# Four blocks on 8 cores: bias products inside the loop, an earlier range flag, and the branch sides of TensorE exchanged

## Chip, cores and metric

The kernel runs on one Trainium2 chip (trn2), as the same program on 8 cores. Each core computes the keys and values of all 2048 tokens and the output of its own 256. The metric is the device time of the slowest core in microseconds (us). Engines: TensorE (PE), VectorE (DVE), ScalarE (ACT), GpSimd (POOL) and SyncE (SP), whose queue issues the DMAs.

## The reference, cut to what matters here

```python
# first block, x is (1, 2048, 128), 16 heads of 8; scale = 128 ** -0.5
q, k, v = (split_heads(x @ W) for W in (Wq, Wk, Wv))
attn = softmax(einsum('bhqd,bhkd->bhqk', q, k) * scale)
bias = rel_table[clip(r[None, :] - r[:, None] + (s - 1), 0, 2 * s - 2)]   # (s, s, h)
bias = bias.reshape(-1).reshape(h, s, s)
out = einsum('bhqk,bhkd->bhqd', attn + bias[None], v)
out = layernorm(out) * gamma + beta
# then: attention with latent keys and a gated mixture of 8 experts, windowed
# attention with rotary positions, and a quantised feed-forward layer
```

The kernel normalises x first, and each block is added to the stream with normalisations around it. The bias stands outside the softmax, so its product with v is computed apart from the attention.

## The kernel before

Tokens lie in 16 tiles of 128 (`C`), in four quarters of 512 (`NQ`, `BANK`). The accumulator memory has eight banks.

**The start.** ACT and DVE normalise x, PE turns it (`turn_x`) and projects keys and queries (`project`) into banks 4 to 7. ACT splits each product into a main part (`split_main`, L1060), DVE takes the low part (L1414) and squares the main part (L1415), in `low_and_squares`, and PE sums the squares by head (`key_norms`, then the `qn` products). DVE takes the maxima of four key banks (L1422), PE turns the bound (L551), and DVE writes the flag `wide` (L1455): only if it is set, scores may leave the safe range of an exponential without shift, and a general side of the program is run. In these data it is not set. PE then makes the values' products (`values_of`, L540), which ACT copies to `V` and DVE spreads into `VAUG` (`spread_values`, L1446), and the bias products of `V` with the table in `tableW` (L565, L568), which ACT takes to `BT` (L1089).

**SP** stores the key parts and the first quarter of query parts, loads the first two heads (`load_heads`, L383 and L384), stores the other query parts (L362), waits for `s_wide`, loads the flag and branches. `loop_loads` issues the quantised weights (L428, semaphore `s_q8`) ahead of head 2, and then each head i when the scores of head i - 2 are made (`f_st`); from head 4 on, two of 16 weight loads (L435) follow each head.

**The loop** (`main_loop`) has 64 passes (4 query quarters of 16 heads), each of 4 steps u. In a step PE makes two pairs of score products (`scores`, L585), ACT takes the exponential of each pair (L1111) and PE multiplies with the values (`values`, L621). Three heads make a run; at its end DVE copies the sum (L1514), PE turns it (`turn_sum`, L629), DVE divides. Banks 0 to 5 hold scores, 6 and 7 hold sums by turns; `CARRY_BANK` is the one free in a run, in which items of the next block are made ahead (`carried`). `bias_step` 1 and 2 stand at u = 3 and 6. Behind the loop PE makes the latent scores (L748, L749) while DVE finishes the last quarter (`finish_group`); at t = 7 PE turns its tokens (L641). Near the end a second, smaller branch skips the general side of the windowed attention.

**The branch on PE** is written as

```python
            too_wide = pe.value_load(wide[0:1, 0:1], min_val=0, max_val=1)
            with pe.If(too_wide):
...
                main_loop(general_scores_of, lambda s, j: 2 * s + j // 2 + C // 2 * (j % 2))
            with pe.Else():
                main_loop(scores, lambda s, j: STEPS * j + s)
```

so the instructions of the general side stand ahead of those of the safe side. Loops are unrolled.

Of the kernel before, what the change touches and what calls it, by code (L numbers as in the profile page):

```python
# [41 lines left out]
BIAS_STEPS = (3, 6)  # L42
# [72 lines left out]
def four_blocks(nc, out, x, w0, rows_in, part_ofin, wt_in, wproj_in, ws_in, ew_in, ebias, fc1_q, fc1_scales, fc2_q, fc2_scales,  # L115
                table, ident_c, flip_c, heads_c, fold_c, order_c, cos_c, sin_c, masks_c, near_c):
    ctx = ExitStack()
    with ctx:
# [61 lines left out]
        kmaxes = sb("kmaxes", [P, NQ])  # L180
        kmax = sb("kmax", [P, 1])
        umax = sb("umax", [P, 1])
        top1 = sb("top1", [1, 1])
        wide = sb("wide", [1, 1], I32)
        row_max = sb("row_max", [P, C])
# [27 lines left out]
        tableW = ring[:, 2:4, :].rearrange("p a b -> p (a b)").rearrange("p (t h) -> p t h", h=H0)  # L213
# [56 lines left out]
        s_main, s_low, s_square, s_warm = sem("main_part_ready"), sem("low_part_ready"), sem("squares_ready"), sem("warm_operand_ready")  # L270
        s_vaug, s_bias, s_biast = sem("values_spread"), sem("bias_products"), sem("bias_products_taken")
        s_scr, s_rest = sem("parts_stored"), sem("later_query_parts_stored")
        s_kmax, s_umax, s_wide = sem("key_norm_max"), sem("bound_max"), sem("range_checked")
# [35 lines left out]
        for name, k in [("x", 4), ("kn", 4), ("v", 4), ("x2", 1), ("gate", 1 + NE), ("xw", 1), ("vw", 1), ("h", 1), ("f", 4), ("end", 0)]:  # L309
            A_at[name] = n  # L310
            n += k
        n = 0
        for name, k in [("k", 4), ("q", 4), ("qn", 1), ("flag", 1), ("proj", 1), ("logits", 1), ("moe", 2 * (1 + NE)), ("wqk", 4), ("z", 1), ("end", 0)]:
            D_at[name] = n
            n += k
# [26 lines left out]

        block = ctx.enter_context(nc.Block())
# [3 lines left out]
        def _(sp):  # L347
# [5 lines left out]
            sp.dma_start(tableW, table).then_inc(s_tab, 16)  # L353
# [3 lines left out]
            def store_parts(k, q, done):  # L357

                at = slice(BANK * q, BANK * (q + 1))
                for n, (part, ready) in enumerate(((main_part[k], s_main), (low_part[k], s_low))):  # L360
                    sp.wait_ge(ready, NQ * k + q + 1)
                    sp.dma_start(q_parts[:, :, n, at] if k else k_parts[:, q, n], part[:, at]).then_inc(done, 16)  # L362
# [49 lines left out]
            def loop_loads(load):  # L412

                for i in range(2, PASSES):
# [9 lines left out]
                    if i == 2:  # L424
# [5 lines left out]
                    sp.wait_ge(f_st, 2 * STEPS * (i - 1))  # L430
                    load(i)

                    if 4 <= i < 12:
                        for n in range(2 * (i - 4), 2 * (i - 4) + 2):
                            sp.dma_start(*weights[n]).then_inc(s_w, 16)  # L435

            with sp.If(too_wide):

                sp.wait_ge(s_rest, 16 * 2 * (NQ - 1))
                sp.wait_ge(s_bias, 1)  # L440
# [29 lines left out]
        def _(pe):  # L470
# [66 lines left out]
            def values_of(g):  # L537
                bk = fill_a(A_at["v"] + g)
                for c in range(4):
                    last = T_.matmul(bk[:, P * c:P * (c + 1)], XT[:, P * (4 * g + c):P * (4 * g + c + 1)], W0[:, 2, :], start=True, stop=True)  # L540
                last.then_inc(s_fa, 1)
# [7 lines left out]
            pe.wait_ge(s_umax, 1)  # L549

            T_.matmul(fill_d(D_at["flag"])[0:1, 0:P], umax[:, :], ident[:, :], start=True, stop=True).then_inc(s_fd, 1)  # L551

            pe.wait_ge(s_da, A_at["v"])
            for g in range(4):
                values_of(g)

            pe.wait_ge(s_tab, 32)
            pe.wait_ge(s_const, 32)  # L560
            pe.wait_ge(s_dd, D_at["qn"])
            pe.wait_ge(s_da, A_at["x2"])
# [3 lines left out]
            for n in range(C):  # L566
                part = banks[32 * (n % 4):32 * (n % 4) + 32, 7, :]
                last = T_.matmul(part[:, 2 * P:2 * P + E], tableW[:, 2 * P - 1:2 * P, n].to_broadcast([P, 32]), V[:, n, :], start=(n < 4), stop=(n >= C - 4))  # L568
            last.then_inc(s_bias, 1)
# [36 lines left out]
            def values(u, tile_of):  # L606
# [4 lines left out]
                if s == 0 and k == 0 and r == 1:  # L611

                    pe.wait_ge(s_biast, 3)
# [53 lines left out]
            def bias_step(n):  # L667
                pe.wait_ge(s_biast, n)
                if n == 1:

                    T_.matmul(banks[:, 7, 0:E], fold[:, 0:1].to_broadcast([P, P]), BT[:, 2 * P:2 * P + E], start=True, stop=True)
                    T_.matmul(banks[:, 7, E:E + 2 * D0], BT[:, P:2 * P], fold[:, 16:32], start=True, stop=True)
                    T_.matmul(banks[:, 7, E + 2 * D0:E + 3 * D0], BT[:, 0:P], fold[:, 24:32], start=True, stop=True).then_inc(s_bias, 1)
                else:

                    for g in range(NQ):
                        at = banks[:, 7, 3 * D0 * g:3 * D0 * (g + 1)]
# [5 lines left out]
            def main_loop(scores, tile_of):  # L683
# [5 lines left out]
                for m in range(4):  # L689
                    scores_of(m)  # L690
                for u in range(STEPS * PASSES + 1):
# [4 lines left out]
                    if u in BIAS_STEPS:  # L696
                        bias_step(1 + BIAS_STEPS.index(u))
# [3 lines left out]
                    step = u - STEPS * (i - i % H0 % RUN)  # L701
                    if step in carried.get(r, {}):
# [35 lines left out]
            with pe.Else():  # L738
                main_loop(scores, lambda s, j: STEPS * j + s)
# [285 lines left out]
        def _(act):  # L1025
# [52 lines left out]

            def take_values(g):
                take(A_at["v"] + g, V[:, 4 * g:4 * g + 4, :].rearrange("p c e -> p (c e)"), bank_a(A_at["v"] + g))  # L1080
# [7 lines left out]
            act.wait_ge(s_bias, 1)  # L1088
            A.activation(BT[:, :], banks[:, 7, 0:2 * P + E], ACT.Copy).then_inc(s_biast, 1)  # L1089

            def take_bias(n):
                act.wait_ge(s_bias, n + 1)
                if n == 1:
# [746 lines left out]
```

## Time and profile before

| | |
|---|---|
| Median of 3 runs | 681.13 us (680.16 to 681.17) |
| The profiled execution | 679.99 us |
| Its span on the slowest core (core 2) | 678.2 us (673.5 to 678.2 over the cores) |
| Instructions | 11326 |
| Busy in the span | PE 622.3, ACT 535.7, DVE 262.4, POOL 15.6 us |
| Mean granted clock of PE, core 2 | 0.974 |

The span runs from a core's first to its last instruction, the profiled time is that of the whole launch. Busy time says how long an engine had an instruction under way, not whether the end depended on it. "issue" is idle time for which the profile shows nothing that the engine waited for. Jumps, flag loads and waits are not shown as work.

### The profile page before, as it was taken

The numbers are of one execution on the slowest core, as the hardware profiler recorded it, in microseconds if no ns is written. First come the engines' busy times: TensorE is split into PE (matmuls) and PEld (weight loads), VectorE is DVE, ScalarE is ACT, GpSimd is POOL, SyncE is SP. The second block draws the span as 40 slices with busy tenths as digits, with TensorE's granted clock in tenths as the row PEclk, the third lists the DMA queues.
The fourth block names the chain that finished last, engine by engine and source line by source line (L and its number), as shares of the span: only waits on it lengthen the run. The fifth ranks groups of instructions, "written<-read, shape, count | busy, mean of one in ns | idle before, by whom it ended". The sixth has DMA issues, their size and how long they took to land.

```text
span 678.2 us, 11326 instructions; the slowest of 8 cores (673.5 to 678.2 us)
## 1 busy us (share of the span) xinstructions
PE 622.3 (92%) x4520; PEld 225.5 (33%) x4524; DVE 262.4 (39%) x838; ACT 535.7 (79%) x635; POOL 15.6 (2%) x17
## 2 busy tenths in 40 slices
PE   2659999999999999999999999999999999889956
PEld 1232322333323232332333333233323344365433
DVE  5721001100373433228321215832213577477262
ACT  3328989999999999999999999999999644122423
POOL 3110000000000000000000000000000000000200
PEclk9887989999999999999999999999999999989989
DMA  7671354422212322122112212212221000000000
GB/s 225 201 164 42 79 159 131 119 71 75 80 64 63 87 74 83 63 65 92 63 63 85 72 63 80 76 62 68 87 64 63 2 2 1 0 1 1 1 4 9
DMA packets 25788, 47.59 MB, mean 70 GB/s; under 512 B 2848, under 2 KB 5152, under 8 KB 25600
## 3 DMA queue, kind: packets, MB, share of 16 engines
q1 hardware_dynamic: 25440, 46.51, 23.1%
q8 instruction: 40, 0.66, 0.4%
q10 hardware_dynamic: 288, 0.26, 0.1%
q14 instruction: 20, 0.16, 0.1%
HBM read 42.24 MB, written 4.52 MB: 69 GB/s over the span
## 4 chain that ended last, share of the span: by engine, by line
PE 80%; DVE 11%; issue 4%; ACT 3%; DMA 2%; SPq 0%; DVEq 0%
PE banks L621 37%; PE banks L585 25%; PE banks L658 2%; PE banks L629 2%; ACT ring L1111 2%; DMA head_q<-q_parts 1%; PE banks L895 1%; PE banks L491 1%; DVE stats L1240 1%; DVE XF L1623 1%; PE banks L756 1%; PE banks L650 1%; PE banks L540 1%; DMA ident<-in_ident 1%; PE banks L748 1%
## 5 line engine op out<-in xcount | busy, mean ns | idle before, releaser
L1111 ACT ACTIVATE ring<-banks 128x1024 f32<-128x1024 f32 x512 | 470.9, 1150 | 14.6 <-PE banks L585 14.5
L621 PE MATMUL banks<-ring,VAUG 128*32 128x512 f32 x2048 | 276.2, 611 | 0.2 <-ACT ring L1111 0.2
L585 PE MATMUL banks<-head_q,head_k 32*128 32x512 f32 x1024 | 197.6, 500 | 10.4 <-issue 7.1
L585 PEld LDWEIGHTS banks<-head_q,head_k 32*128 32x128 f32 x1024 | 85.2, 183 | 213.1 <-ACT ring L1111 179.4
L1514 DVE COPY acc_sb<-banks 128x512 f32<-128x512 f32 x24 | 16.6, 691 | 143.5 <-PE banks L621 143.4
L621 PEld LDWEIGHTS banks<-ring,VAUG 128*32 128x32 f32 x2048 | 40.7, 109 | 64.3 <-issue 62.0
L1378 DVE TENSOR_REDUCE group_max<-banks 128x1 f32<-128x512 f32 x36 | 24.9, 692 | 66.2 <-PE banks L658 66.2
L1517 DVE TENSOR_REDUCE added<-banks 128x108 f32<-128x432 f32 (+1 forms) x24 | 13.4, 558 | 79.5 <-PE banks L629 79.5
L1131 ACT ACTIVATE ring<-banks 128x640 f32<-128x640 f32 x32 | 20.8, 701 | 22.2 <-PE banks L749 22.2
L491 PE MATMUL banks<-QP,ident 128*128 128x512 bf16 x90 | 22.0, 400 | 3.8 <-issue 3.7
L1037 ACT ACTIVATE dev<-spread 128x4 f32<-128x4 f32 (+2 forms) x10 | 2.0, 203 | 23.7 <-DVE spread L1250 17.7
L748 PE MATMUL banks<-latent_q,QP 96*128 96x320 bf16 x64 | 18.2, 301 | 0.8 <-DVE latent_q L1537 0.5
L749 PE MATMUL banks<-latent_q,QP 99*128 99x320 bf16 x64 | 18.1, 300 | 0.0
L658 PE MATMUL banks<-QP,latent_q 96*128 96x512 bf16 x48 | 17.7, 388 | 0.0
L1225 POOL TENSOR_SCALAR ring<-ring,heads 128x256 f32<-128x256 f32 x4 | 4.0, 997 | 579.0 <-DVE ring L1648 578.7
L629 PEld LDWEIGHTS banks<-ident,acc_sb 128*128 128x128 f32 x96 | 10.1, 141 | 21.0 <-issue 18.4
L629 PE MATMUL banks<-ident,acc_sb 128*128 128x128 f32 x96 | 15.8, 287 | 0.8 <-DVE acc_sb L1514 0.8
L658 PEld LDWEIGHTS banks<-QP,latent_q 96*128 96x128 bf16 x48 | 4.4, 96 | 32.5 <-issue 30.2
L505 PE MATMUL banks<-ident,XN 128*128 128x128 f32 x16 | 4.1, 407 | 12.0 <-ACT XN L1049 12.0
L491 PEld LDWEIGHTS banks<-QP,ident 128*128 128x128 bf16 x94 | 9.5, 103 | 15.2 <-issue 6.3
L1140 ACT ACTIVATE XT<-banks 128x320 f32<-128x320 f32 x9 | 3.9, 435 | 11.0 <-PE banks L844 11.0
L756 PE MATMUL banks<-ring,VM 128*32 128x320 f32 x128 | 11.9, 444 | 0.0
(282 smaller groups left out, 472.4 us busy)
## 6 DMA issues: line engine op xcount, KB each, us to landing
head_k<-k_parts SPq DMA_DIRECT2D x64, 256.0 KB
head_q<-q_parts SPq DMA_DIRECT2D x64, 256.0 KB
ring<-in_table SPq DMA_DIRECT2D x1, 2048.0 KB, 12.5
eT<-in_ew SPq DMA_DIRECT2D x4, 384.0 KB, 6.0
X<-in_x SPq DMA_DIRECT2D x4, 256.0 KB, 6.3
k_parts<-KP SPq DMA_DIRECT2D x4, 256.0 KB, 3.0
k_parts<-XN SPq DMA_DIRECT2D x4, 256.0 KB, 3.3
q_parts<-QP SPq DMA_DIRECT2D x4, 256.0 KB, 8.0
```

Source lines behind the costliest of these rows:

```text
L491: T_.matmul(bk, ident16[:, :], QP[:, 2, 0:BANK], start=True, stop=True)
L585: last = T_.matmul(banks[:, 2 * (m % 3) + y, :], SK[b][rows_of, P * s:P * (s + 1)].bitcast(F32R), SQ[b][rows_of, :].bitcast(F32R), start=T ...
L621: last = T_.matmul(banks[32 * j:32 * (j + 1), 6 + r % 2, :], VAUG[:, tile_of(s, j), h // RUN, START[k]:START[k] + 32], ring[:, u % RING, B ...
L629: last = T_.transpose(banks[:, 6 + r % 2, P * n:P * (n + 1)], acc_sb[:, r % 2, P * n:P * (n + 1)], ident[:, :])
L658: last = T_.matmul(bk, SQ0[0:KN, h, P * t:P * (t + 1)], NK[0][0:KN, BANK * g:BANK * (g + 1)], start=True, stop=True)
L748: T_.matmul(bk, NK[0][0:KN, P * t:P * (t + 1)], SQ0[0:KN, 2 * pr + z, SEEN], start=True, stop=False)
L749: last = T_.matmul(bk, NK[1][0:KS, P * t:P * (t + 1)], SQ1[0:KS, 2 * pr + z, SEEN], start=False, stop=True)
L756: T_.matmul(banks[D2 * h:D2 * (h + 1), at, SEEN], VM[:, t, :], lprobs[:, t % RING, h, SEEN], start=(t == first), stop=(t == final))
L1111: A.activation(ring[:, u % RING, 2 * BANK * x_:2 * BANK * (x_ + 1)].rearrange("p (a n) -> p a n", a=2), banks[:, 2 * (m % 3):2 * (m % 3) + ...
L1131: A.activation(lprobs[:, t % RING, 2 * pr:2 * pr + 2, SEEN], banks[:, 2 * (m % 2):2 * (m % 2) + 2, SEEN], ACT.Exp, scale=float(D2) ** -0.5 ...
L1378: v.tensor_reduce(group_max[:, item[2], g:g + 1], bk, AX.X, ALU.max).then_inc(e_taken, 1)
L1514: v.tensor_copy(acc_sb[:, r % 2, :], bank).then_inc(f_copied, 1)
```

## The change

- PE projects the four query quarters in a row. POOL squares the four key quarters and the first query quarter, DVE the second, ACT the third and fourth. The key norms are made with 32 columns of weights in one bank, as the query norms. Two columns of maxima (`norm_tops`) are turned by PE, and DVE makes the bound by head and writes `narrow` and `wide`.
- The values' products of groups 0 and 1 stand between the norm products, those of 2 and 3 between the second and third score pair. ACT spreads groups 0 and 1, DVE 2 and 3, straight from the banks; POOL copies `V` back out of `VAUG` afterwards.
- The table is loaded in two parts into `eT` and `WT`. Weights start at head 7, when the bias products are made (`s_bias`); the quantised weights follow head 3.
- The bias products are made in steps 4 to 11 of run 1, in the carry bank, and the bias steps in steps 5 and 8 of run 2. DVE takes them (`take_bias`) and no longer ACT, ahead of the run's sum.
- On PE, `If(safe)` holds the loop; the general side is the `Else` behind it. SP's and DVE's branches stay as they were.

```diff
-BIAS_STEPS = (3, 6)
+BIAS_RUN, BIAS_FROM, BIAS_STEPS = 1, 4, (5, 8)
+BIAS_ROUNDS = tuple(((0, j),) for j in range(4)) + tuple(((kind, j), (kind, j + 1)) for kind in (1, 2) for j in (0, 2))
+TABLE_HEAD = 192
+FIRST_WEIGHTS = 7
...
-            sp.dma_start(tableW, table).then_inc(s_tab, 16)
+            sp.dma_start(flat_eT, table[:, 0:TABLE_HEAD].rearrange("p t h -> p (t h)")).then_inc(s_tab, 16)
+            sp.dma_start(flat_WT[:, 0:(2 * P - TABLE_HEAD) * H0], table[:, TABLE_HEAD:2 * P].rearrange("p t h -> p (t h)")).then_inc(s_tab, 16)
...
+        def value_bank(g):
+            return banks[:, (0, 1, 7, 6)[g], :]
+        def spread_values(copy, engine, g):
+            engine.wait_ge(s_vp, g + 1)
+            got = value_bank(g).rearrange("p (c h d) -> p c h d", c=4, d=D0)
+            for k in range(RUN):
+                n = len(range(k, H0, RUN))
+                last = copy(VAUG[:, 4 * g:4 * g + 4, 0:n, AT[k]:AT[k] + D0], got[:, :, k::RUN, :])
+            return last
...
-                    if i == 2:
+                    sp.wait_ge(f_st, 2 * STEPS * (i - 1))
+                    load(i)
+                    if i == 3:
...
+                    if i == FIRST_WEIGHTS:
+                        sp.wait_ge(s_bias, 1)
+                    if 0 <= i - FIRST_WEIGHTS < WEIGHT_LOADS // 2:
...
+            for q in range(NQ):
+                project("q", q, 0)
+            def values_of(g):
+                if g < 2:
+                    pe.wait_ge(s_da, g + 1)
+                if g == 3:
+                    pe.wait_ge(s_dd, D_at["proj"])
+                for c in range(4):
+                    last = T_.matmul(value_bank(g)[:, P * c:P * (c + 1)], XT[:, P * (4 * g + c):P * (4 * g + c + 1)], W0[:, 2, :], start=True, stop=True)
+                last.then_inc(s_vp, 1)
+            def norms_of(name, k):
+                bk = fill_d(D_at[name])
+                for q in range(NQ):
+                    last = T_.matmul(bk[32 * q:32 * (q + 1), :], heads16[:, 0:32], squares[:, NQ * k + q, :], start=True, stop=True)
+                last.then_inc(s_fd, 1)
             pe.wait_ge(s_i16, 1)
-            def key_norms(q):
-                bk = fill_a(A_at["kn"] + q)
-                pe.wait_ge(s_square, q + 1)
-                T_.matmul(bk, heads16[:, :], squares[:, q, :], start=True, stop=True).then_inc(s_fa, 1)
-            project("q", 0, 0)
-            for q in range(NQ):
-                if q + 1 < NQ:
-                    project("q", q + 1, 0)
-                key_norms(q)
...
-            bk = fill_d(D_at["qn"])
-            pe.wait_ge(s_square, 2 * NQ)
-            for q in range(NQ):
-                last = T_.matmul(bk[32 * q:32 * (q + 1), :], heads16[:, 0:32], squares[:, NQ + q, :], start=True, stop=True)
+            pe.wait_ge(s_sqp, NQ)
+            values_of(0)
+            norms_of("kn", 0)
+            pe.wait_ge(s_sqp, NQ + 1)
+            pe.wait_ge(s_sqd, 1)
+            pe.wait_ge(s_sqa, 2)
+            norms_of("qn", 1)
+            values_of(1)
+            pe.wait_ge(s_umax, 1)
...
+            bk = fill_d(D_at["flag"])
+            for z in range(2):
+                last = T_.matmul(bk[0:1, P * z:P * (z + 1)], norm_tops[:, z:z + 1], ident[:, :], start=True, stop=True)
...
-            for n in range(C):
-                part = banks[32 * (n % 4):32 * (n % 4) + 32, 7, :]
-                T_.matmul(part[:, 0:2 * P], V[:, n, E - 32:E], tableW[:, :, n], start=(n < 4), stop=(n >= C - 4))
...
-            pe.wait_ge(s_vaug, 4)
-            pe.wait_ge(s_biast, 1)
-            free_banks(A_at["x2"], D_at["proj"])
...
+                if m == 0:
+                    pe.wait_ge(s_va, 2)
+                if m == 1:
+                    pe.wait_ge(s_da, A_at["x2"])
+                if m == 2:
+                    pe.wait_ge(s_dd, D_at["proj"])
...
+                if u == 0:
+                    pe.wait_ge(s_vd, 2)
+                    pe.wait_ge(s_va, 2)
+                if s == 0 and k == 0 and r in (BIAS_RUN + 1, BIAS_RUN + 2):
+                    pe.wait_ge(s_biast, 1 if r == BIAS_RUN + 1 else 3)
...
+            def bias_product(j, bk):
+                if j == 0:
+                    pe.wait_ge(f_done, BIAS_RUN)
+                    pe.wait_ge(s_vback, 1)
+                    pe.wait_ge(s_tab, 48)
+                for kind, first in BIAS_ROUNDS[j]:
+                    for n in range(4 * first, 4 * first + 4):
+                        part = bk[32 * (n % 4):32 * (n % 4) + 32, :]
+                        if kind < 2:
+                            at, rel = ((slice(0, TABLE_HEAD), table_head), (slice(TABLE_HEAD, 2 * P), table_tail))[kind]
+                            T_.matmul(part[:, at], V[:, n, E - 32:E], rel[:, :, n], start=(n < 4), stop=(n >= C - 4))
+                        else:
+                            last = T_.matmul(part[:, 2 * P:2 * P + E], table_tail[:, 2 * P - 1 - TABLE_HEAD:2 * P - TABLE_HEAD, n].to_broadcast([P, 32]), V[:, n, :],
+                                             start=(n < 4), stop=(n >= C - 4))
+                if j == 7:
+                    last.then_inc(s_bias, 1)
...
-                for m in range(4):
+                for m in range(2):
+                    scores_of(m)
+                if first_values:
+                    values_of(2)
+                    values_of(3)
+                for m in range(2, 4):
...
+                    if r == BIAS_RUN and step >= BIAS_FROM:
+                        bias_product(step - BIAS_FROM, CARRY_BANK(r))
+                    if r == BIAS_RUN + 1 and step in BIAS_STEPS:
+                        bias_step(1 + BIAS_STEPS.index(step), CARRY_BANK(r))
...
-            too_wide = pe.value_load(wide[0:1, 0:1], min_val=0, max_val=1)
-            with pe.If(too_wide):
+            safe = pe.value_load(narrow[0:1, 0:1], min_val=0, max_val=1)
+            with pe.If(safe):
+                main_loop(scores, lambda s, j: STEPS * j + s, True)
+            with pe.Else():
+                values_of(2)
+                values_of(3)
+                pe.wait_ge(s_vd, 2)
+                pe.wait_ge(s_va, 2)
+                free_banks(A_at["x2"], D_at["proj"])
...
-            with pe.Else():
-                main_loop(scores, lambda s, j: STEPS * j + s)
...
+                if n >= NQ + 2:
+                    act.wait_ge(s_main, n + 1)
+                    A.activation(squares[:, n, :], main_part[1][:, BANK * (n - NQ):BANK * (n - NQ + 1)], ACT.Square).then_inc(s_sqa, 1)
+            act.wait_ge(s_zero, 1)
             for g in range(2):
-                take_values(g)
-            for g in range(2, 4):
-                take_values(g)
+                spread_values(A.copy, act, g).then_inc(s_va, 1)
...
+            for n in range(NQ + 1):
+                k, q = divmod(n, NQ)
+                col = slice(BANK * q, BANK * (q + 1))
+                pool.wait_ge(s_main, n + 1)
+                G.tensor_tensor(squares[:, n, :], main_part[k][:, col], main_part[k][:, col], ALU.mult).then_inc(s_sqp, 1)
+            pool.wait_ge(s_vd, 2)
+            pool.wait_ge(s_va, 2)
+            for k in range(RUN):
+                last = G.tensor_copy(V[:, :, :].rearrange("p c (h d) -> p c h d", d=D0)[:, :, k::RUN, :], VAUG[:, :, 0:len(range(k, H0, RUN)), AT[k]:AT[k] + D0])
+            last.then_inc(s_vback, 1)
...
+            for n in range(len(steps)):
+                low_part_of(n)
+                if n == NQ + 1:
+                    q1 = main_part[1][:, BANK:2 * BANK]
+                    v.tensor_tensor(squares[:, n, :], q1, q1, ALU.mult).then_inc(s_sqd, 1)
+            for z, name in enumerate(("kn", "qn")):
+                dve.wait_ge(s_fd, D_at[name] + 1)
+                v.tensor_reduce(norm_tops[:, z:z + 1], bank_d(D_at[name]), AX.X, ALU.max).then_inc(s_dd, 1)
+            dve.wait_ge(s_dd, D_at["flag"])
+            v.sem_inc(s_umax, 1)
+            dve.wait_ge(s_fd, D_at["flag"] + 1)
+            link(v.tensor_reduce(head_tops[:, :, :], bank_d(D_at["flag"])[0:1, 0:2 * P].rearrange("p (z y h) -> p z h y", z=2, h=32), AX.X, ALU.max))
             v.sem_inc(s_dd, 1)
-            v.tensor_tensor(umax[:, :], umax[:, :], kmax[:, :], ALU.mult).then_inc(s_umax, 1)
...
+            link(v.tensor_tensor(head_tops[:, 0, :], head_tops[:, 0, :], head_tops[:, 1, :], ALU.mult))
+            link(v.tensor_reduce(top1[:, :], head_tops[:, 0, :], AX.X, ALU.max))
+            v.tensor_scalar(narrow[:, :], top1[:, :], SAFE_SQUARE / BOUND, None, ALU.is_le)
+            v.tensor_scalar(wide[:, :], top1[:, :], SAFE_SQUARE / BOUND, None, ALU.is_gt).then_inc(s_wide, 1)
             dve.wait_ge(s_zero, 1)
-            spread_values(0)
-            dve.wait_ge(s_fd, D_at["flag"] + 1)
-            link(v.tensor_reduce(top1[:, :], bank_d(D_at["flag"])[0:1, 0:P], AX.X, ALU.max))
-            v.tensor_scalar(wide[:, :], top1[:, :], SAFE_SQUARE, None, ALU.is_gt).then_inc(s_wide, 1)
+            for g in range(2, 4):
+                spread_values(v.tensor_copy, dve, g).then_inc(s_vd, 1)
```

## Rows read from the trace of the kernel before

**Rows 1.** Page head and busy time of the engines.
```profile
span 678.2 us, 11326 instructions; the slowest of 8 cores (673.5 to 678.2 us)
...
PE 622.3 (92%) x4520; PEld 225.5 (33%) x4524; DVE 262.4 (39%) x838; ACT 535.7 (79%) x635; POOL 15.6 (2%) x17
```

**Rows 2.** Chain of waits, 0 to 110 us: start, length, what.
```profile
43.49 7.09 issue
...
85.59 7.60 DMA head_q<-q_parts
```

**Rows 3.** Timeline, 20 to 65 us: start, length, engine, line, operation, idle before.
```profile
23.85 0.68 DVE L1415 TENSOR_TENSOR ring<-QP 128x512 bf16<-128x512 f32 x1
...
32.51 5.49 PE L540 MATMUL banks<-W,XT 128*128 128x128 f32 x32
...
36.37 0.14 DVE L1455 TENSOR_SCALAR wide<-top 1x1 int32<-1x1 f32 x1
36.88 2.61 DVE L1446 COPY VAUG<-banks 128x192 f32<-128x192 f32 x9 [0.36 <-ACT V L1030]
...
38.77 3.84 PE L565 MATMUL banks<-ring,V 128*32 128x256 f32 x32 [0.78 <-ACT V L1030]
...
42.42 1.07 PE L568 MATMUL banks<-V,ring 128*32 128x128 f32 x32
...
43.56 0.49 ACT L1089 ACTIVATE BT<-banks 128x384 f32<-128x384 f32 x1 [3.42 <-PE banks L568]
...
50.58 1.22 PE L585 MATMUL banks<-head_q,head_k 32*128 32x512 f32 x6 [7.09 <-issue]
```

**Rows 4.** Timeline of SP's DMA issues, 28 to 52 us.
```profile
28.58 0.58 SPq L383 DMA_DIRECT2D head_k<-k_parts  x1
...
36.32 0.44 SPq L362 DMA_DIRECT2D q_parts<-O  x1
44.81 0.82 SPq L428 DMA_DIRECT2D KP<-in_fc_q  x2
```

**Rows 5.** Timeline of the loop: PE, 78 to 112 us, and ACT, 70 to 140 us.
```profile
84.47 0.51 PE L585 MATMUL banks<-head_q,head_k 32*128 32x512 f32 x4
...
85.90 0.72 PE L585 MATMUL banks<-head_q,head_k 32*128 32x512 f32 x4
...
98.20 42.27 ACT L1111 ACTIVATE ring<-banks 128x1024 f32<-128x1024 f32 x46 [0.19 <-PE banks L585]
```

**Rows 6.** Timeline of POOL, 0 to 640 us.
```profile
22.76 1.04 POOL L1209 CAST QP<-QP 128x512 bf16<-128x512 f32 x1 [15.43 <-ACT QP L1060]
...
47.14 1.80 POOL L1218 MEMSET QP<- 3x2048 bf16 x1 [21.20 <-DMA q_parts<-O]
627.66 4.27 POOL L1225 TENSOR_SCALAR ring<-ring,heads 128x256 f32<-128x256 f32 x4 [578.72 <-DVE ring L1648]
```

**Rows 7.** Timeline around the branch over the general window side, 650 to 680 us.
```profile
650.80 1.28 ACT L1041 ACT_TABLE_LOAD   x1 [0.32 <-issue]
...
656.04 0.97 PEld L936 LDWEIGHTS banks<-wproj,X 128*128 128x128 f32 x8 [2.48 <-issue]
...
660.37 0.13 PEld L491 LDWEIGHTS banks<-QP,ident 128*128 128x128 bf16 x2 [3.36 <-issue]
```

**Rows 8.** DMA totals of 30 to 32 and of 32 to 34 us.
```profile
DMA packets 192, 0.36 MB, mean 180 GB/s; under 512 B 16, under 2 KB 16, under 8 KB 192
...
DMA packets 229, 0.44 MB, mean 218 GB/s; under 512 B 16, under 2 KB 16, under 8 KB 229
```

**Rows 9.** Timeline of ACT, 60 to 78 us.
```profile
69.09 0.25 ACT L1099 ACTIVATE edge<-banks 128x96 f32<-128x96 f32 x1 [1.64 <-PE banks L679]
```

**Rows 10.** Busy time by stretch, PEclk the granted clock (1.00 is 2.4 GHz).
```profile
55.00:60.00 5.00, 5.00 (x28) 0.98 (x24) 0.00 (x1) 3.61 (x5) 0.00 (x0) 0.51 0.00 0
```

**Rows 11.** Timeline at the loop's end and in the latent part.
```profile
534.76 0.66 PE L629 MATMUL banks<-ident,acc_sb 128*128 128x128 f32 x4 [0.81 <-DVE acc_sb L1514]
...
553.56 0.63 PE L641 MATMUL banks<-ident,XN 128*128 128x128 f32 x4 [0.87 <-DVE XN L1278]
```

More of the change, by code:

```diff
@@ L308, in four_blocks @@
         n = 0
-        for name, k in [("x", 4), ("kn", 4), ("v", 4), ("x2", 1), ("gate", 1 + NE), ("xw", 1), ("vw", 1), ("h", 1), ("f", 4), ("end", 0)]:
+        for name, k in [("x", 4), ("x2", 1), ("gate", 1 + NE), ("xw", 1), ("vw", 1), ("h", 1), ("f", 4), ("end", 0)]:
             A_at[name] = n
@@ L312, in four_blocks @@
         n = 0
-        for name, k in [("k", 4), ("q", 4), ("qn", 1), ("flag", 1), ("proj", 1), ("logits", 1), ("moe", 2 * (1 + NE)), ("wqk", 4), ("z", 1), ("end", 0)]:
+        for name, k in [("k", 4), ("q", 4), ("kn", 1), ("qn", 1), ("flag", 1), ("proj", 1), ("logits", 1), ("moe", 2 * (1 + NE)), ("wqk", 4), ("z", 1), ("end", 0)]:
             D_at[name] = n
@@ L352, in _ @@
             sp.dma_start(flip[:, :, :], flip_c).then_inc(s_tab, 16)
-            sp.dma_start(tableW, table).then_inc(s_tab, 16)
+            sp.dma_start(flat_eT, table[:, 0:TABLE_HEAD].rearrange("p t h -> p (t h)")).then_inc(s_tab, 16)
+            sp.dma_start(flat_WT[:, 0:(2 * P - TABLE_HEAD) * H0], table[:, TABLE_HEAD:2 * P].rearrange("p t h -> p (t h)")).then_inc(s_tab, 16)
             def store_parts(k, q, done):
                 at = slice(BANK * q, BANK * (q + 1))
-                for n, (part, ready) in enumerate(((main_part[k], s_main), (low_part[k], s_low))):
+                for n, (part, ready) in enumerate(((main_part[k], s_main), (low_part[k], s_dd))):
                     sp.wait_ge(ready, NQ * k + q + 1)
@@ L428, in loop_loads @@
                             sp.dma_start(dst, src).then_inc(s_q8, 16)
[L430 to L434, printed above, removed]
+                    if i == FIRST_WEIGHTS:
+                        sp.wait_ge(s_bias, 1)
+                    if 0 <= i - FIRST_WEIGHTS < WEIGHT_LOADS // 2:
+                        for n in range(2 * (i - FIRST_WEIGHTS), 2 * (i - FIRST_WEIGHTS) + 2):
                             sp.dma_start(*weights[n]).then_inc(s_w, 16)
@@ L680, in bias_step, with main_loop @@
                     last.then_inc(s_bias, 1)
-            def main_loop(scores, tile_of):
+            def main_loop(scores, tile_of, first_values=False):
                 def scores_of(m):
@@ L1435, in _ @@
-            link(v.tensor_reduce(umax[:, :], bank_d(D_at["qn"]), AX.X, ALU.max))
-            v.sem_inc(s_dd, 1)
-            v.tensor_tensor(umax[:, :], umax[:, :], kmax[:, :], ALU.mult).then_inc(s_umax, 1)
-            def spread_values(g):
-                dve.wait_ge(s_da, A_at["v"] + g + 1)
-                got = bank_a(A_at["v"] + g).rearrange("p (c h d) -> p c h d", c=4, d=D0)
-                for k in range(RUN):
-                    n = len(range(k, H0, RUN))
-                    last = v.tensor_copy(VAUG[:, 4 * g:4 * g + 4, 0:n, AT[k]:AT[k] + D0], got[:, :, k::RUN, :])
-                last.then_inc(s_vaug, 1)
+                v.tensor_tensor(low_part[k][:, col].bitcast(F32R), bank_d(at + q), main_part[k][:, col], ALU.subtract).then_inc(s_dd, 1)
@@ L1456, in _ @@
             dve.wait_ge(s_wide, 1)
-            v.sem_inc(s_dd, 1)
-            for g in range(1, 4):
-                spread_values(g)
             too_wide = dve.value_load(wide[0:1, 0:1], min_val=0, max_val=1)
@@ L1493, in _, with take_bias @@
             v.tensor_tensor(W2[:, :, :], W2[:, :, :], W2s[:, :, :], ALU.mult).then_inc(s_deq, 1)
+            def take_bias(n, bk):
+                dve.wait_ge(s_bias, n + 1)
+                if n == 0:
+                    v.tensor_copy(BT[:, :], bk[:, 0:2 * P + E]).then_inc(s_biast, 1)
+                elif n == 1:
+                    v.tensor_copy(base[:, 0, :], bk[:, 0:E])
+                    v.tensor_copy(corr[:, 0:3, :].rearrange("p a d -> p (a d)"), bk[:, E:E + 3 * D0])
+                    v.tensor_copy(corr[:, 3:5, :].rearrange("p a d -> p (a d)"), bk[:, E:E + 2 * D0])
+                    v.tensor_copy(corr[:, 5, :], bk[:, E + D0:E + 2 * D0]).then_inc(s_biast, 1)
+                else:
+                    v.tensor_copy(edge[:, :, :].rearrange("p g d -> p (g d)"), bk[:, 0:NQ * 3 * D0]).then_inc(s_biast, 1)
             dve.wait_ge(s_rest, 16 * 2 * (NQ - 1))
```

98 lines of the change are left out of this document (26 added, 72 removed).

## Prediction

> **What bounds the kernel now.** I read first the page head [rows 1]: TensorE (PE) is busy for 92% of the span, and its profiled execution took 679.99 us, 1.8 more than its span. A share like that says nothing about single stages, so I went on to the chain of waits. It has one large piece that is no work at all: 7.09 us of "issue" from 43.49 us on [rows 2]. Then the time order around it [rows 3]. The reader is to see four things there: DVE makes eight squares of 0.68 us each in the same queue as the low parts; the flag `wide` is only written at 36.37; the values' products (5.49 us) and the bias products (3.84 and 1.07 us) follow on PE; and after ACT has taken them (43.56 + 0.49 = 44.05) the first score product stands at 50.58, although nothing is computed in between. PE there loads the flag and jumps over the general side into the loop, so 50.58 - 44.05 = 6.5 us are the flag load and the jump. SP does the same at 36.76 and issues again at 44.81 [rows 4], 8.1 us later. Last I looked at the loop itself [rows 5]. ACT's exponentials run without a gap (46 in 42.27 us, 0.92 each, so 1.84 us for a step u), and PE waits for ACT: between the score products of two steps lie 1.43 us when PE is behind (84.47 to 85.90), so PE has 1.84 - 1.43 = 0.41 us of slack in a step. The loop is ACT's, what counts is when it starts and what stalls it.
>
> **The start.** Without PE's key norms between the query projections and without squares in DVE's queue, the low parts follow ACT's splits. The fourth query quarter is split at about 25.6 (ACT has one square more in between, 0.6 us by its copies) and its low part is ready at 26.3. POOL makes five squares of 512 columns. No POOL product of two tensors is in the trace; a cast of 512 columns took 1.04 us, a product with a column 4.27/4 = 1.07 us for 256 columns [rows 6]. Bounds: 1.04 and, twice the latter, 2.1 us. I take 1.6; the fifth, the first query quarter, is then done at about 25.5 to 27.5. By the Trainium skill (GPSIMD Engine Reference, section 3.1) a two-input product costs about 2.6 cycles an element, an estimate of 1.1 us for 512, in which case POOL would never be the last. Query norms then end at about 27.5, DVE's two maxima at 28.5, the flag product at 29.3, and the small DVE chain of five (0.14 to 0.3 us each) at 30.6. So `wide` and `narrow` are ready 5.8 us earlier than the old 36.37 + 0.14. With a flag load like that of ACT, which passes load and a short jump in 0.32 us [rows 7], PE is at its first score at 31. Falling through costs nothing beyond that; the upper bound is that of a jump, 6.5 us.
>
> Now something else is last: the first two heads. SP issues them from 28.58 on [rows 4], a few tenths earlier after the change; a head is 0.5 MB (two tiles of 128 by 512 words), and 0.36 MB came in from 30 to 32 us and 0.44 in the next two [rows 8], so head 0 is there at about 32.6 to 33. The flag is thus hidden under this load by 2 us, and so is POOL up to its upper bound. ACT spreads two groups of values (at about 29.5), loads its table and is ready at 31. First score: 33.0 instead of 50.58, **-17.6 us**. If nothing but the flag's fall-through went wrong it would be 37.5.
>
> **What comes back on PE.** Two of four groups of value products now stand between score pairs 1 and 2: half of 5.49 is **+2.7**. DVE's spread of the last group (2.61/3 = 0.87, [rows 3]) lies beside score pairs 2 and 3. The bias products, 3.84 + 1.07 less their overlap = 4.7 us, go into eight neighbouring steps of run 1; eight times 0.41 of slack hides 3.3, **+1.4** (bounds: 0 if PE is ahead far enough, 4.7 if nothing is hidden). The splitting of the first kind into 192 and 64 columns adds 16 pairs of instructions with the same columns, inside these bounds. The two later bias steps are the same PE instructions in run 2 instead of run 0, and their stall of ACT (1.64 us before the copy at 69.09, [rows 9]) I expect there again: 0. ACT's five small copies move to DVE, which waits for PE most of the time: 0, at most a gain of 1. The granted clock is 0.5, the 1.2 GHz level, for the first ten microseconds of the old loop, after PE had stood still [rows 10]. I assume as long a stretch after the shorter standstill: 0.
>
> **SP.** Its stores still end at 36.76, and it then jumps as before: 8.1 us, so head 2 is asked for at 44.8 in both kernels. Before, nobody needed it until 66. Now eight steps of the loop take 33.0 + 2.7 + 8 x 1.84 = 50.4 at full clock, 53 with half of them at the low clock. In the old trace 0.5 MB landed within 7.6 us at worst, beside weights [rows 2], which is 53.0; the q8 weights no longer stand before it. The q8 weights come after head 3 now, at about 52 to 61, and DVE dequantises them (2.3 us) before it may take the first run's sum at about 62. **+0.5**, bounds 0 and 5 (2.7 for the head, 2.3 for the dequantising). Waiting for the bias before the weights at head 7 costs SP about a microsecond and no one else anything: the heads 7 and 8 are loaded a pass ahead.
>
> **The jump is moved, not removed.** The general side now lies between the loop and the latent part, and PE must jump over it. Before, PE went from the last transposes (534.76, 0.66 us) into the latent scores with no gap [rows 11]. The nearest row for a jump on PE with quiet DMA queues is that over the general window side: the last weight load ends at 656.04 + 0.97 = 657.01, the next is at 660.37, so 3.4 us with its flag load [rows 7]. The other bound is the old jump's 6.5 us, taken while query parts were still being stored (POOL sees the last one land at 47.14, [rows 6]). I take 3.4, as the queues are empty at the loop's end. Of it PE had 0.9 to spare, since it waits that long for DVE at 553.56, whose chain of normalisations is the longer one in between [rows 11]: **+2.5** (0 to 5.6). The Trainium skill (Runtime: NRT & Kernel Launch, section on instruction fetch) says that a taken branch to a target outside the fetched window stalls until it is fetched. By that rule the short jump of ACT and the long ones of PE are two kinds, and the old 7 us would come back in part. Were the 0.32 us of ACT the price of any jump, this term would be 0.
>
> **Sum.** -17.6 + 2.7 + 1.4 + 0.5 + 2.5 = -10.5. From 679.99 that is 669.5; the median of the shown runs lies 1.1 above the profiled execution, so I say **670.6 us**, 1.5% less.
>
> **Rivals.** (a) The return jump costs as much as the first: PE stands for 6.5 us at the loop's end, +3.1: 673.7. For it: both cross the same code. Against: DMA is idle there. (b) The loop starves after its first two heads, since SP's jump has not become shorter: up to +5 on the above minus the 0.5 taken, 675.1. For it: SP's 8.1 us; against: 0.5 MB need no 7.6 us when little else is under way. (c) No return: PE's sequencer reaches the jump while the last transposes still wait for DVE's copy, or a far jump is cheap on quiet queues: 668.1. (d) The other side: the q8 weights are the new bound. DVE may not take the first sum before it has dequantised, PE's transposes wait for DVE, and the values behind them stand in the same queue. From a landing at 61 the whole gain is gone if they land more than 10.5 us later, at about 71; at 15 us late, with head loads and weights in one SP queue, it would be 685.6. Against it: 1 MB landed 5.5 us after its last issue before, at twice the other traffic. (e) The bias products stall ACT with all of their time and the flag's fall-through costs a jump: +3.3 and +4.5, 678.4; nearly no change.
>
> **Chances.** Forecast with (c) 0.66, its own range 667 to 673.5; (a) 0.14; (b) 0.10; (e) 0.05; (d) 0.05. Two in ten lie outside 665.5 to 676.5: above it most of (d) and (e), and tails on both sides, a low clock that ends sooner below. A change of 0.2% (1.4 us) is about what this measurement can tell. Faster 0.93 (all of the forecast, (a), (b) and most of (e)), within 0.2% 0.02, slower 0.05 ((d)).
>
> **What would show it.** `wide` written near 30.6 and the first L585-type product near 33, released by the head load; SP's next issue still 8 us after its last store; eight steps of about 2.0 to 2.2 us instead of 1.84 in run 1; a gap of 3 to 4 us with "issue" on PE between the last transposes and the first latent scores, and no wait for DVE's tokens after it. I am wrong if the first score comes after 38, if a wait on a head load of over 3 us stands behind pass 1, or if PE's gap at the loop's end is absent or twice as long.

## Result and the profile after

The changed kernel took 678.16 us, the median of 12 runs (674.5 to 681.13), beside 680.89 us for the kernel before in 12 runs beside it: a ratio of 0.9952, 95% interval 0.9933 to 0.9971. Predicted was 670.6 us, within 665.5 to 676.5, so the measured time lies 1.7 us above the range. The sign was right, the size was not. The profiled execution took 674.5 us and is the lowest of its runs; against the 679.99 us of the profiled execution before that is 5.5 us less. The prediction's sum was 10.5 less. In some executions of either kernel the cores of one die run several per cent longer at a lower clock; the ratios here and below leave these out.

The page of the changed kernel (first its head, then the busy time of the engines) answers to [rows 1]:

```profile
span 672.7 us, 11380 instructions; the slowest of 8 cores (666.4 to 672.7 us)
...
PE 618.5 (92%) x4554; PEld 227.8 (34%) x4558; DVE 257.0 (38%) x828; ACT 535.7 (80%) x633; POOL 22.5 (3%) x25
```

As before, these shares say nothing of a stage. The timeline around the start does (columns: start, length, engine, line, operation, idle before and its releaser). It answers to [rows 3, 4, 6]:

```profile
22.39 1.04 POOL L1247 TENSOR_TENSOR ring<-QP 128x512 bf16<-128x512 f32 x1
...
27.94 0.58 SPq L404 DMA_DIRECT2D head_k<-k_parts  x1
...
28.94 0.14 DVE L1476 TENSOR_SCALAR narrow<-top 1x1 int32<-1x1 f32 x1
29.01 0.13 DVE L1477 TENSOR_SCALAR wide<-top 1x1 int32<-1x1 f32 x1
...
36.46 0.80 PE L602 MATMUL banks<-head_q,head_k 32*128 32x512 f32 x4 [8.54 <-DMA head_q<-q_parts]
37.19 3.78 PE L557 MATMUL banks<-W,XT 128*128 128x128 f32 x16
...
41.74 5.61 ACT L1146 ACTIVATE ring<-banks 128x1024 f32<-128x1024 f32 x6 [2.50 <-PE banks L602]
...
45.69 0.57 SPq L404 DMA_DIRECT2D head_k<-k_parts  x1
```

The reader is to see that the flag is known at 28.9 (36.4 before), that PE then stands all the same until 36.46, and that what releases it is the load of the first head, not the flag. The chain of waits (start, length, what) shows the same link with its length:

```profile
27.94 0.58 SPq L404
28.56 7.86 DMA head_q<-q_parts
```

The 7.86 us there stand where 7.09 us of "issue" stood [rows 2]. The second place is the loop's end, answering to [rows 11]:

```profile
520.28 0.66 PE L650 MATMUL banks<-ident,acc_sb 128*128 128x128 f32 x4 [0.81 <-DVE acc_sb L1553]
...
524.36 0.42 PE L801 MATMUL banks<-latent_q,QP 96*128 96x320 bf16 x1 [3.42 <-issue]
524.84 0.47 PE L801 MATMUL banks<-latent_q,QP 96*128 96x320 bf16 x1
...
525.68 0.70 ACT L1166 ACTIVATE ring<-banks 128x640 f32<-128x640 f32 x1 [7.33 <-PE banks L802]
```

PE stands for 3.42 us in the jump over the general side, and ACT waits 7.33 us in all between its last exponential of the loop and the first of the latent part. The stretches around it (length, busy time and instructions of PE, weight load, DVE, ACT and POOL, then granted clock, DMA share, GB/s) show what the standstill leaves behind:

```profile
519.00:524.00 5.00, 1.12 (x12) 0.42 (x4) 3.55 (x18) 0.00 (x0) 0.00 (x0) 0.90 0.02 3
524.00:530.00 6.00, 5.64 (x28) 2.54 (x32) 5.45 (x25) 2.81 (x4) 0.00 (x0) 0.51 0.01 3
530.00:545.00 15.00, 15.00 (x152) 7.21 (x148) 8.67 (x44) 7.79 (x12) 0.00 (x0) 1.00 0.01 2
```

For six microseconds after the jump the clock is at its 1.2 GHz level, and a latent score product takes 0.47 us instead of 0.30. The third place is the branch over the general window side, answering to [rows 7] (weight loads of PE):

```profile
646.50 0.97 PEld L989 LDWEIGHTS banks<-wproj,X 128*128 128x128 f32 x8 [2.48 <-issue]
651.01 0.13 PEld L513 LDWEIGHTS banks<-QP,ident 128*128 128x128 bf16 x2 [3.54 <-issue]
654.33 0.10 PEld L513 LDWEIGHTS banks<-QP,ident 128*128 128x128 bf16 x1 [3.19 <-issue]
```

Before there was one standstill of 3.36 us; now there are two, with two weight loads between them. The diff touches nothing here.

**The account.** Medians over the eight cores of each profile, in us:

| point in the kernel | before | changed | difference |
|---|---|---|---|
| first exponential of the loop | 50.23 | 37.24 | -13.0 |
| last exponential of the loop ends | 530.49 | 517.44 | -13.05 |
| DVE's first step on the last latent products (L1550 before, L1589 changed) | 580.79 | 571.74 | -9.05 |
| end of the core's span | 676.0 | 670.35 | -5.65 |

So 13 us are won before the loop, 4.0 are given back between the loop and the latent result, and another 3.4 in the last stage.

### The profile page after: what moved, and what is told of

Read it like the earlier page. It is cut to its first block, busy times and chain, and to the rows that moved or that the text cites. A ratio compares the mean times of both kernels' runs of the same rounds, so it can differ in the third digit from the quotient of the medians.

```text
span 672.7 us, 11380 instructions; the slowest of 8 cores (666.4 to 672.7 us)
## 1 busy us (share of the span) xinstructions
PE 618.5 (92%) x4554; PEld 227.8 (34%) x4558; DVE 257.0 (38%) x828; ACT 535.7 (80%) x633; POOL 22.5 (3%) x25
## 4 chain that ended last, share of the span: by engine, by line
PE 80%; DVE 8%; DMA 6%; issue 3%; ACT 2%; SPq 1%; DVEq 0%
PE banks L642 35%; PE banks L602 24%; DMA head_q<-q_parts 3%; PE banks L679 2%; PE banks L650 2%; PE banks L801 2%; PE banks L809 2%; PE banks L802 1%; PE banks L811 1%; ACT ring L1146 1%; PE banks L513 1%; DMA W2s<-in_fc_scales 1%; PE banks L948 1%; PE banks L533 1%; DVE XF L1662 1%
## 5 line engine op out<-in xcount | busy, mean ns | idle before, releaser
L642 PE MATMUL banks<-ring,VAUG 128*32 128x512 f32 x2048 | 272.9, 605 | 0.2 <-ACT ring L1146 0.2
L602 PE MATMUL banks<-head_q,head_k 32*128 32x512 f32 x1024 | 193.4, 496 | 10.8 <-DMA head_q<-q_parts 10.3
L602 PEld LDWEIGHTS banks<-head_q,head_k 32*128 32x128 f32 x1024 | 83.8, 182 | 204.7 <-ACT ring L1146 163.9
L801 PE MATMUL banks<-latent_q,QP 96*128 96x320 bf16 x64 | 19.6, 322 | 3.9 <-issue 3.4
L802 PE MATMUL banks<-latent_q,QP 99*128 99x320 bf16 x64 | 19.6, 321 | 0.0
L650 PEld LDWEIGHTS banks<-ident,acc_sb 128*128 128x128 f32 x96 | 10.1, 141 | 21.2 <-issue 17.6
```

Of the source, the lines that this page charges most:

```text
L602: last = T_.matmul(banks[:, 2 * (m % 3) + y, :], SK[b][rows_of, P * s:P * (s + 1)].bitcast(F32R), SQ[b][rows_of, :].bitcast(F32R), start=T ...
L642: last = T_.matmul(banks[32 * j:32 * (j + 1), 6 + r % 2, :], VAUG[:, tile_of(s, j), h // RUN, START[k]:START[k] + 32], ring[:, u % RING, B ...
L650: last = T_.transpose(banks[:, 6 + r % 2, P * n:P * (n + 1)], acc_sb[:, r % 2, P * n:P * (n + 1)], ident[:, :])
L801: T_.matmul(bk, NK[0][0:KN, P * t:P * (t + 1)], SQ0[0:KN, 2 * pr + z, SEEN], start=True, stop=False)
L802: last = T_.matmul(bk, NK[1][0:KS, P * t:P * (t + 1)], SQ1[0:KS, 2 * pr + z, SEEN], start=False, stop=True)
```

## Experiments

Four kernels ran later, one after the other on one chip, with 29 runs of the kernel before among them (681.41 us). Whether it is the chip of the first set of runs the results don't say. Besides the ratio of the slowest cores I give the median span of all cores of the compared runs, split by the core's mean granted clock (below 0.95, or not), for the reason that the first run shows.

**The changed kernel again, unedited.**

> The changed kernel, unchanged, as the control of this group. Its first profiled execution took 674.5 us where the median of its runs is 678.2, so that profile lies at the lower end. If the rest comes from single cores that are late at some place, the spans by core spread over 8 to 12 us again, and the trace of a later core shows where; if it is the whole chip, all eight cores move together. Expected ratio to before 0.995.

Measured: 682.78 us, ratio 1.0033 (1.0008 to 1.0058): here it is not faster but slightly slower. Of its 88 core values 74 have a mean clock below 0.95 (0.923 at the lowest); of the 208 of the kernel before, on the same chip, 4. The cores of the changed kernel that kept the clock have a median span of 671.3 us, 5.7 less than the 677.0 of the kernel before, as in the account above. Those below 0.95 have 677.8. The profile shows where, by the stretches of core 0, and then of core 2, of the same execution:

```profile
core 0 of [0, 1, 2, 3, 4, 5, 6, 7], span 667.3 us
...
24.00:28.00 4.00, 2.99 (x26) 1.91 (x25) 2.93 (x5) 2.78 (x10) 0.00 (x0) 1.00 0.64 207
...
60.00:90.00 30.00, 30.00 (x296) 10.52 (x296) 5.70 (x11) 29.43 (x33) 0.00 (x0) 1.00 0.29 81
90.00:120.00 30.00, 30.00 (x216) 10.64 (x209) 3.16 (x12) 28.80 (x33) 0.00 (x0) 1.00 0.52 152
```

```profile
core 2 of [0, 1, 2, 3, 4, 5, 6, 7], span 679.3 us
...
24.00:28.00 4.00, 3.38 (x29) 2.40 (x27) 2.88 (x5) 2.55 (x8) 0.00 (x0) 0.88 0.69 207
...
60.00:90.00 30.00, 27.99 (x248) 8.87 (x244) 3.93 (x8) 25.48 (x27) 0.00 (x0) 0.81 0.30 81
90.00:120.00 30.00, 29.87 (x218) 10.53 (x210) 3.83 (x11) 26.80 (x30) 0.00 (x0) 0.81 0.52 137
120.00:150.00 30.00, 29.71 (x198) 8.18 (x196) 2.88 (x7) 28.97 (x32) 0.00 (x0) 0.81 0.40 116
150.00:185.00 35.00, 35.00 (x240) 10.35 (x236) 11.49 (x50) 34.51 (x39) 0.00 (x0) 0.82 0.26 74
185.00:220.00 35.00, 35.00 (x242) 10.70 (x235) 17.22 (x57) 33.96 (x38) 0.00 (x0) 1.00 0.25 77
```

Core 2's clock falls while PE is busy for 3.38 of 4 us, so this is not the fall after a standstill. It then stays at 0.81 to 0.82, a value between the levels of 1.2 and 2.4 GHz, until about 185 us. ACT gets 27 exponentials done in 60 to 90 us where core 0 gets 33, and its short gaps there are waits for PE's score products: PE has become the loop's bound. From the first exponential to the last, core 0 needs 479.1 us and core 2 487.65, which is 8.6 us of loop. One piece of that is another wait, on core 2:

```profile
71.43 3.79 ACT L1146 ACTIVATE ring<-banks 128x1024 f32<-128x1024 f32 x4 [2.33 <-PE banks L602]
```

DVE gets the quantised weights on this core only at 67.16 us (60.74 on core 0), takes the first run's sum after it has dequantised them, and PE and ACT wait behind it. The cores 3, 5, 6 and 7 have no such wait, a mean clock below 0.95 too, and loops of 485.0 to 487.1 us.

The Trainium skill (TensorE: Matmul & The Clock Gate, Seeing it yourself) tells of a peak-current limiter that takes a whole die to 13/16 of full clock, which is 0.8125. The level agrees with 0.81. The whole die does not: cores 0 and 1 of die 0 stay at 1.00 while cores 2 and 3 of the same die show 0.81. That this limiter is what acts is not shown.

**The sides of PE's branch as before.** The loop stands behind the general side again, so PE jumps into it and falls out of it:

```diff
-            safe = pe.value_load(narrow[0:1, 0:1], min_val=0, max_val=1)
-            with pe.If(safe):
-                main_loop(scores, lambda s, j: STEPS * j + s, True)
-            with pe.Else():
+            too_wide = pe.value_load(wide[0:1, 0:1], min_val=0, max_val=1)
+            with pe.If(too_wide):
...
+            with pe.Else():
+                main_loop(scores, lambda s, j: STEPS * j + s, True)
```

> The changed kernel with the general side ahead of the safe side again on TensorE; all else as in the changed kernel. Theory A (the return jump is what cost the gain, and the first jump would have been hidden): TensorE jumps at about 29 us, while the first head is still being loaded until 36.5, so the first score product stays at 36 to 37 us; the gap from the last exponential of the loop to the first latent one falls from 7.0 back to 3.2 us, no low clock follows it, and the tokens of the last quarter are turned 4 to 5 us earlier against the loop's end. The run gets 4 us faster than the changed kernel if the jump near the end costs as much as there. Rival B (the first jump is needed early): the first score moves to 38 to 40 us, and the run gains under 2 us. The place of the second branch's target moves by a handful of instructions here, which can give or take 3 us at the end: read from the trace apart.

Measured: 678.23 us, the median of only four compared runs, ratio 0.9948 (0.9933 to 0.9963); the median of all six is 680.09. By cores of like clock the spans are 673.05 against 677.75 for the changed kernel (below 0.95) and 666.65 against 671.35 (the others): 4.7 us less in each. The loop starts no later, 37.45 against 37.58, median of cores. The timeline of core 4 at the loop's end:

```profile
518.98 0.66 PE L650 MATMUL banks<-ident,acc_sb 128*128 128x128 f32 x4 [0.81 <-DVE acc_sb L1553]
519.47 0.30 PE L801 MATMUL banks<-latent_q,QP 96*128 96x320 bf16 x1
...
520.28 1.30 ACT L1166 ACTIVATE ring<-banks 128x640 f32<-128x640 f32 x2 [3.24 <-PE banks L802]
```

There is no standstill and the products take 0.30 us; ACT waits 3.24 us, on all eight cores, against 6.3 to 7.2 in the changed kernel. The last stage, counted from DVE's first step on the last latent products, is as long as there (97.3 to 99.1 and 97.2 to 99.3 us), so the gain is not from a branch target that moved. So the fall-through into the loop buys nothing, since PE's jump is over before the first head lands, and the jump out of the loop costs all it does.

**Eight products more in the general window side**, which never runs, so that the code behind it lies further on:

```diff
+                for _ in range(8):
+                    T_.matmul(banks[0:HALFKEYS, 1, 0:P], XTo[:, 0:HALFKEYS], WT[:, WV, :], start=True, stop=True)
```

> The changed kernel with eight more products (16 instructions) in the general side of the windowed attention, which is jumped over and never run; the computation is the same. Theory: in the changed kernel the jump over that side ends two or so instructions ahead of the end of a block of instructions, so that TensorE stands still twice (3.5 and 3.2 us) where it stood once before the change (3.4). Sixteen instructions more put the target at the head of the next block: one standstill of 3.4 us, the products that keep the clock up start 3.2 us earlier, and the run gets 3 us faster. Rival: the second standstill comes from something else (the DMA of that moment, or the place of the other branch); then nothing moves, or 3 us appear elsewhere.

Measured: 680.31 us, ratio 0.9986 (0.9968 to 1.0003); by like clock 674.9 and 668.3, which is 2.9 and 3.0 less than the changed kernel. From DVE's first step on the last latent products to the end it takes 94.1 to 96.2 us (97.2 to 99.3 in the changed kernel in this set, 94.3 to 96.1 before). The weight loads of its core 4:

```profile
647.29 0.97 PEld L989 LDWEIGHTS banks<-wproj,X 128*128 128x128 f32 x8 [2.48 <-issue]
651.85 0.13 PEld L513 LDWEIGHTS banks<-QP,ident 128*128 128x128 bf16 x2 [3.59 <-issue]
652.26 0.15 PEld L513 LDWEIGHTS banks<-QP,ident 128*128 128x128 bf16 x1 [0.27 <-issue]
```

One standstill again, on all eight cores; the changed kernel has two on all eight, in both sets. Instructions that are never executed take 3 us off the spans. In the changed kernel each of the two standstills has its fetch in the totals of the DMA (GB/s by slice of 646 to 656 us, then the queue), one instruction packet of 16 KB for each:

```profile
GB/s 0 0 0 0 0 0 0 0 66 0 0 0 0 0 0 0 0 0 0 0 0 0 66 0 0 0 0 0 0 0 0 0 0 0 0 0 0 0 0 0
...
q8 instruction: 2, 0.03, 1.6%
```

That the jump's target lay just ahead of the end of such a block, so that a second block had to be fetched after two instructions, fits both kernels; the addresses themselves are not on record. The Trainium skill (Runtime: NRT & Kernel Launch, Instruction fetch mechanics) says that instructions are fetched in blocks of 16 KiB and that a taken branch out of the fetched ones waits for its block; the trace agrees, with 3.54 and 3.19 us for the two above.

**The first heads' loads without the stores behind them.** SP has the loads of heads 0 and 1 under way and waits for head 0 before it issues the stores of the other query parts, in the changed kernel:

```diff
+            sp.wait_ge(f_load[0], 32)
```

> The changed kernel in which SP waits for the first head's load before it issues the other query stores. Theory: the first head's load, complete at 36.4 us, 8.5 us after its first issue, shares the DMA engines with the stores issued behind it; without them it is complete at 33 and the first score moves from 36.5 to about 33.5, while SP's branch moves from 36.9 to 39 or 40 us and head 2 is asked for at 47 to 48 instead of 45.7. The net gain is 2 to 3 us if head 2 is in time, and below 1 if it is not. Rival: the load itself takes that long (two heads of 0.5 MB at the rate of that stretch); then the first score stays at 36.5 and the run gets 1 to 3 us slower through the later head 2.

Measured: 682.16 us, ratio 1.0014 (0.9999 to 1.0028). The first exponential comes at 36.09 instead of 37.58, 1.5 us earlier; by like clock the spans are 677.5 and 671.4, no different from 677.8 and 671.3. So about 1.5 us of the first head's wait come from the stores beside it. The rest, the other head's load beside it or the transfer's own time, was not split.

The gain did not reach the end, and the expected reason does not hold: head 2 is asked for at 42.8 to 45.9 us over the cores, against 43.6 to 47.2 in the changed kernel, so not later. In the traced execution three cores lose it at the first run's sum. Core 1 (DVE, then PE):

```profile
69.20 0.43 DVE L1513 TENSOR_SCALAR W<-KP 128x512 f32<-128x512 int32 x1 [28.82 <-DMA W2s<-in_fc_scales]
72.19 1.11 PE L651 MATMUL banks<-ident,acc_sb 128*128 128x128 f32 x4 [2.83 <-DVE acc_sb L1554]
```

The quantised weights land late, DVE must dequantise them before it takes the sum, and ACT stands for 2.3 to 3.8 us on the cores 0, 1 and 4. There the weights reach DVE at 66.0 to 69.2 us, on the others at 58.7 to 64.6. The loops of the three take 492.9 to 494.3 us, those of the other five 484.2 to 487.9 (485.0 to 487.7 on the cores of like clock in the changed kernel). PE also waits for heads on these cores, for up to 2.24 us, so not all of the difference is the weights'. This is the prediction's rival (d) at a small size. Whether it takes the gain in the other executions too the record does not say.

## Why the prediction missed

**The range flag: early enough, and it ceased to matter.** Predicted at 30.6, measured at 28.94. POOL's product took 1.04 us, the lower bound, and not 1.6, so its fifth was done at 23.43 and the query norms, at 25.91, waited last for DVE's low part. The Trainium skill (GPSIMD Engine Reference, section 3.1) gives 2.6 cycles an element for such a product, an estimate of 1.1 us; the trace agrees. That the head's load would then be last was right too.

**The first score: mis-sized.** Predicted 33.0, measured 36.46. The step that failed is "head 0 is there at about 32.6 to 33": I divided the head's bytes by the rate of [rows 8], but its query half landed only 7.86 us after its issue. The row that fits was in my own list, 7.60 us for a head beside other loads [rows 2]. On the two profiled cores the term was -14.1, not -17.6; by the medians of the account, at the first exponential, -13.0.

**The loop: terms wrong one by one, right as a sum.** Values: ACT stood for 2.50 us against 2.7 predicted. Bias products: 1.4 predicted, and at full clock ACT showed no stall (37 exponentials in 34.53 us); PE had run ahead far enough. SP stayed at its jump, with the next issue at 45.69 against 44.8 predicted. The quantised weights came late as foreseen (foreseen for 61, DVE released at 64.33), without a stall of ACT. Around 100 us ACT waits twice:

```profile
101.41 1.94 ACT L1146 ACTIVATE ring<-banks 128x1024 f32<-128x1024 f32 x2 [0.39 <-PE banks L602]
104.74 12.02 ACT L1146 ACTIVATE ring<-banks 128x1024 f32<-128x1024 f32 x13 [1.40 <-PE banks L602]
```

The first follows a head that PE waited for (0.84 us at 99.45; the old loop had such a wait too, 1.27 us of ACT at 96.07). The second stands behind the products of the second bias step, which end at 104.05, and is the stall that the prediction expected again. Together the loop ended 13.05 us earlier; -17.6 + 2.7 + 1.4 + 0.5 makes -13.0. That agreement is chance: the loop itself is no longer than before, and the 4.6 us added for it equal what was too much at the start. The new stall of 2.50 us is paid for by stalls of the old loop's first steps that are gone. From its first exponential (50 us before, 37 now) to 100 us ACT stood for 3.7 to 7.2 us over the cores before, and for 2.2 to 3.1 us now. The clock may well have a part in it that the prediction put at nothing: it assumed as long a stretch at the low level as before, ten microseconds [rows 10]; now the granted clock is 0.50 in 36 to 41 us and 0.93 in 41 to 46.

**The way out of the loop: the jump right, its wake missed.** Predicted 3.4 us of standstill, measured 3.42, and 2.9 to 3.4 on all cores. But the term was +2.5, and it is +4.0 at the latent result. I gave PE the 0.87 us for which it waits on DVE [rows 11] and nothing for the clock. But behind the jump six microseconds at 0.51 put it further back, and in the end DVE waited 5.40 us for PE (row L1398 of DVE at 544.33) where before PE had waited for DVE. From the loop's last exponential to the products on the last quarter's tokens it is 24.1 to 26.0 us over the cores, against 20.7 before. The prediction costed the low clock after the first standstill [rows 10] and left it out after the second.

**The window branch: not in the sum.** +3.4 us come from a place that the change does not edit. The prediction read its standstill as the price of a jump; it did not ask whether that price depends on where the code lies. These two, 1.5 and 3.4, are the 4.9 us between the predicted 10.5 and the 5.65 of the account.

**From cores to time: the spread was taken as given.** The prediction added 1.1 us for the way from the profiled execution to the median of the runs; for the changed kernel it is 3.7 us. That is the other 2.5 of the 7.6 us by which the time was missed. The time is that of the slowest core, and in the first set that one lies 4.05 us above the execution's median core, against 2.8 us for the kernel before in the later set. (The single cores of the kernel before in the first set are on record only for its profiled execution, where it is 2.2.) The slowest cores had a mean clock of 0.969 where the median is 0.975. What widens the spread is not shown.

**The clock: not in the rivals.** In the first set none of the changed kernel's 96 core values lies below 0.95. In the later set 74 of 88 do, in the traced execution through the 0.81 of the early loop, and that takes back all of the gain. None of the prediction's rivals held a granted clock that falls under load.

What stays open: which part of the change brings on the 0.81, and why one set of runs shows it and the other not. It is there in all four variants run, so neither the sides of the branch, nor the place of the code, nor the order of the first loads is it. POOL's squares, the early start right behind the projections, and the bias products inside the loop were not separated. The early start is a suspect: from 24 to 28 us PE is busy for 0.9 to 1.7 of 4 us over the cores before, and for 3.0 to 3.4 in the changed kernel. But that does not tell the changed kernel's cores apart: core 2 above and core 6 of the first profile show 3.38 and 3.30 us there, one at 0.88 and one at 1.00. A kernel with the squares back on DVE, and one with PE held before its first score, would be the next two. Nor was a version run that has both the old sides and the shifted code; by the two differences, 4.7 and 3.0, an estimate is 7 to 8 us below the changed kernel, if they add.

## What to carry to other kernels

A standstill that is removed only counts up to the next event that is late: look for the wait behind it by its landing time beside like traffic, not by bytes over rate. A jump that is moved takes a stretch at the low clock with it, and an edit ahead of a branch moves the code behind it, which here was worth 3 us either way. And a kernel on eight cores is timed by its slowest: when PE and the other engines are made busier at once, read the granted clock of every core, and in more than one set of runs, before believing the gain of one profile.

## What the runs showed of the hardware

- A product of two fp32 tiles of 128x512 to bf16 on POOL takes 1.04 us, as long as its cast of the same shape [rows 6].
- PE's jump over the general side at the loop's end costs 2.9 to 3.4 us of standstill at quiet DMA queues, over the eight cores of the first profile. The jump near the end costs one standstill (3.3 to 3.9 us over the cores before) or two (2.7 to 3.7 and 2.9 to 3.2 us), by where its code lies; the two come with one instruction packet of 16 KB each.
- The granted clock of PE can be 0.81 for some 150 us while PE is busy, on some cores of a die and not on others. The changed kernel had a mean clock below 0.95 in 74 of 88 core values in one set of runs and in none of 96 in another, the kernel before in 4 of 208.
- Two loads for one head, issued with a second head's and with stores behind them, landed 7.86 us after the issue of the second; without the stores the first exponential came 1.5 us earlier.
